# One rotary table with the factor 1/8 in Exp, six probability buffers, and a new order of all steps

### What does this kernel compute?

```python
q = q * c + _rot_half(q) * sn            # 16 query heads of 64
k = k * c + _rot_half(k) * sn            # 4 key heads, each shared by 4 query heads
scores = einsum('bhqd,bhkd->bhqk', q, k) / sqrt(64)
scores = scores + causal_bias
attn = softmax(scores, axis=-1)
out = einsum('bhqk,bhkd->bhqd', attn, v)
x = x + out @ wo
x = x + moe(rms(x))                      # 8 experts, the best 2 of each token count
```

### What does the change do?

The rotary table is held once, without the factor 1/8 for the queries, and the factor is the scale of Exp. The row maximum that is subtracted inside the scores is then that of the unscaled scores. The buffers of probabilities go from four to six. Every entry of the table of places, but for a few, is new; the kinds and the number of the steps are the same. Some of the entries are shown.

```diff
-SBUFS, PBUFS = 2, 4
+SBUFS, PBUFS = 2, 6
+HEAD_SCALE = 0.125
...
-        "query_weights_high": (81,),
+        "query_weights_high": (51,),
...
-        "weights4_low": (226,),
+        "weights4_low": (247,),
-        "weights4_high": (221,),
-        "scale_weights3": (66, 107, 109),
+        "weights4_high": (132,),
+        "scale_weights3": (66, 72, 85),
...
-        "binades3": (138, 141, 143),
+        "binades3": (138, 141, 167),
-        "round_weights3": (180, 189, 200),
+        "round_weights3": (181, 190, 202),
...
-        "keys_low": (14, 225),
+        "keys_low": (14, 235),
-        "quantise_input3": (247, 294),
+        "quantise_input3": (254, 295),
...
-        rope = sb("rope", [P, 4, SEQ])
+        rope = sb("rope", [P, 2, SEQ])
...
-            return rope[:, 2 * (j == KEYS) + part, half_cols(h)]
+            return rope[:, part, half_cols(h)]
...
-                nc.scalar.activation(probs_block[:, b % PBUFS, :], bank[2 + b % SBUFS], ACT.Exp).then_inc(block_exp, 1)
+                nc.scalar.activation(probs_block[:, b % PBUFS, :], bank[2 + b % SBUFS], ACT.Exp, scale=HEAD_SCALE).then_inc(block_exp, 1)
...
-    rope = np.stack([cos * np.float32(0.125), sin * np.float32(0.125), cos, sin], axis=1).astype(np.float32)
+    rope = np.stack([cos, sin], axis=1).astype(np.float32)
...
-        m["rope_own"] = rope[:, 0:2, own]
+        m["rope_own"] = rope[:, :, own]
```

More of the change, by code:

```diff
@@ L410 @@
 PLACES = {
[L411 to L418, removed]
-        "context_low": (1, 166),
-        "x_low": (12, 23, 90, 117, 129, 164, 308, 360),
@@ L421 @@
-        "constants": (42,),
-        "keys_low": (14, 225),
[L423 to L430, removed]
@@ L431 @@
-        "context_probs": (39, 41, 44, 48, 51, 62, 64, 69, 73, 79, 329, 333, 337, 347, 352, 387, 396, 398, 403, 413),
-        "context_values": (43, 52, 54, 57, 63, 71, 78, 82, 84, 85, 332, 336, 338, 351, 354, 404, 410, 412, 420, 424),
-        "mean": (19,),
+        "masks": (5, 299),
+        "context_high": (0, 130),
+        "ln_stats": (2, 9, 81, 101, 114, 151, 233, 286, 298, 349, 367, 459),
+        "ln_rsqrt": (3, 11, 83, 105, 118, 152, 246, 288, 300, 352, 368, 480),
+        "keys_high": (7, 237),
@@ new lines @@
+        "ln_norm": (4, 15, 86, 108, 123, 154, 251, 292, 303, 354, 370, 531),
+        "x_high": (8, 19, 91, 113, 128, 163, 307, 357),
+        "ln_features": (6, 18, 89, 111, 127, 157, 304, 356),
+        "context_low": (1, 166),
+        "x_low": (10, 20, 93, 117, 131, 164, 308, 359),
+        "constants": (45,),
+        "keys_low": (14, 235),
+        "context_rows": (13, 21, 30, 53, 315, 323, 366, 371),
+        "spread": (16, 23, 28, 191, 220, 222),
+        "context_max": (17, 24, 48, 55, 321, 325, 369, 375),
@@ new lines @@
+        "maxima_out": (29, 60, 330, 379),
+        "place": (25, 27, 31, 200, 226, 228),
+        "maxima": (26, 58, 329, 378),
+        "context_scores": (35, 36, 39, 42, 46, 62, 63, 65, 69, 76, 331, 332, 334, 343, 347, 383, 390, 392, 399, 403),
+        "absolute_sums": (12,),
+        "context_probs": (37, 40, 43, 47, 50, 64, 68, 74, 75, 78, 333, 335, 337, 346, 351, 387, 396, 398, 406, 422),
+        "context_values": (49, 54, 56, 59, 61, 71, 79, 82, 84, 87, 336, 338, 339, 350, 353, 405, 409, 411, 415, 429),
@@ L434 @@
+        "mean": (22,),
         "mean_scale": (32,),
-        "context_normal": (67, 88, 356, 439),
-        "context_features": (72, 94, 361, 443),
-        "context_turn": (70, 91, 359, 442),
-        "query_weights_high": (81,),
+        "context_normal": (67, 88, 355, 438),
+        "context_features": (73, 96, 360, 445),
+        "context_turn": (70, 92, 358, 442),
+        "query_weights_high": (51,),
         "absolute_max3": (33,),
-        "stage_out": (74, 96, 105, 145, 224, 278, 295, 346, 363, 447),
@@ L441 @@
-        "values_of2": (87, 100),
-        "add": (76, 99, 112, 147, 233, 282, 297, 349, 366, 459),
+        "stage_out": (77, 95, 107, 146, 224, 279, 296, 345, 362, 447),
+        "values_of2": (90, 103),
+        "add": (80, 99, 112, 148, 231, 284, 297, 348, 365, 456),
         "ternary": (34, 38),
[L444 to L449, removed]
@@ L450 @@
-        "scales3": (58,),
-        "relu": (97, 102, 122, 125),
[39 rows of a table removed]
[L491 to L499, removed]
[5 rows of a table removed]
-        "rotate": (384, 391, 392, 411, 414, 423, 425, 441, 450, 485, 471, 487, 584, 575, 588, 613, 623, 651, 644, 717, 728,
[4 rows of a table removed]
@@ L510 @@
-        "rope": (388, 394, 401, 415, 421, 426, 431, 457, 465, 489, 483, 497, 589, 579, 595, 617, 654, 661, 646, 721, 736, 743,
[4 rows of a table removed]
-        "high": (395, 405, 408, 422, 435, 445, 453, 467, 475, 503, 512, 526, 604, 596, 599, 655, 665, 671, 663, 729, 745, 771,
[4 rows of a table removed]
-        "ones_beside_values": (400,),
-        "low": (397, 409, 417, 428, 444, 455, 477, 481, 498, 519, 525, 553, 636, 610, 630, 658, 674, 676, 680, 738, 764, 774,
[4 rows of a table removed]
-        "values_out": (463, 432, 606, 740, 830, 976, 1172, 1259, 1335, 1489, 1712, 1786, 1847, 1979, 2028, 2022),
@@ L527 @@
-        "rows": (419, 427, 434, 437, 449, 460, 466, 472, 495, 500, 509, 511, 531, 533, 546, 550, 677, 684, 690, 698, 708, 718,
[5 rows of a table removed]
-        "max": (430, 433, 436, 448, 462, 470, 492, 494, 501, 505, 515, 517, 537, 545, 549, 556, 681, 687, 694, 702, 712, 724,
[5 rows of a table removed]
-        "shift": (440, 451, 480, 506, 514, 522, 551, 561, 691, 707, 731, 758, 798, 841, 858, 883, 921, 928, 938, 967, 992,
-        998, 1012, 1022, 1198, 1233, 1248, 1273, 1309, 1345, 1378, 1395, 1414, 1441, 1481, 1484, 1503, 1516, 1532, 1542, 1716,
@@ L541 @@
-        1732, 1756, 1793, 1825, 1843, 1864, 1884, 2040, 2073, 2098, 2122),
-        "block": (452, 454, 469, 479, 482, 518, 520, 524, 527, 558, 559, 567, 693, 695, 706, 711, 715, 723, 726, 735, 755,
[6 rows of a table removed]
-        "probs": (458, 461, 476, 484, 490, 521, 523, 529, 535, 563, 570, 572, 697, 700, 710, 714, 719, 727, 742, 752, 761,
[6 rows of a table removed]
-        "select_x": (569,),
-        "values": (486, 488, 491, 504, 507, 536, 540, 542, 554, 573, 576, 577, 701, 704, 733, 744, 747, 751, 753, 772, 775,
[6 rows of a table removed]
-        "normalise": (496, 508, 510, 541, 557, 562, 578, 582, 756, 759, 807, 860, 863, 892, 923, 925, 965, 966, 994, 997,
@@ L565 @@
-        1023, 1025, 1039, 1041, 1250, 1305, 1318, 1346, 1381, 1383, 1423, 1444, 1472, 1475, 1518, 1522, 1541, 1544, 1557,
-        1559, 1761, 1768, 1814, 1862, 1866, 1892, 1908, 1913, 2097, 2100, 2133, 2141),
-        "turn": (499, 513, 516, 544, 564, 566, 583, 585, 765, 766, 827, 869, 871, 902, 931, 934, 973, 982, 999, 1003, 1026,
-        1030, 1042, 1043, 1266, 1320, 1324, 1360, 1388, 1403, 1427, 1450, 1490, 1495, 1526, 1528, 1545, 1548, 1560, 1562,
-        1772, 1781, 1828, 1868, 1872, 1895, 1915, 1917, 2101, 2115, 2140, 2143),
@@ L570 @@
-        "out": (502, 532, 538, 547, 568, 574, 586, 587, 768, 769, 829, 873, 875, 913, 936, 939, 978, 985, 1010, 1014, 1031,
-        1033, 1045, 1046, 1270, 1322, 1326, 1374, 1406, 1408, 1455, 1463, 1494, 1499, 1530, 1533, 1549, 1552, 1565, 1566,
-        1780, 1783, 1830, 1875, 1879, 1904, 1918, 1919, 2104, 2121, 2142, 2145),
-        "w_high": (493, 594, 560, 592, 528, 615, 548, 590, 1075, 1080, 1090, 1112, 1120, 1115, 1122, 1129, 1595, 1605, 1610,
-        1615, 1625, 1641, 1639, 1651),
-        "wo": (591, 961, 1050, 1474, 1567, 1922),
@@ L576 @@
-        "add_attn": (602, 977, 1056, 1487, 1571, 1927),
-        "w_low": (600, 598, 593, 597, 638, 642, 607, 634, 1102, 1088, 1106, 1116, 1127, 1121, 1137, 1133, 1604, 1618, 1620,
-        1644, 1628, 1647, 1655, 1653),
-        "route": (614, 1044, 1076, 1558, 1590, 1932, 2154),
-        "top": (619, 1047, 1081, 1561, 1594, 1934, 2155),
[3 rows of a table removed]
-        "silu": (625, 629, 635, 645, 650, 660, 678, 683, 1051, 1052, 1059, 1069, 1074, 1083, 1095, 1097, 1111, 1118, 1131,
-        1139, 1152, 1158, 1181, 1188, 1568, 1574, 1579, 1588, 1592, 1603, 1608, 1617, 1627, 1634, 1643, 1657, 1669, 1676,
@@ L586 @@
-        1693, 1702, 1937, 1940, 1945, 1954, 1957, 1965, 1971, 1975),
-        "gate": (628, 632, 641, 647, 656, 666, 682, 685, 1053, 1054, 1064, 1072, 1077, 1085, 1098, 1099, 1113, 1125, 1135,
-        1142, 1154, 1167, 1189, 1193, 1569, 1576, 1585, 1589, 1598, 1607, 1614, 1621, 1630, 1637, 1649, 1664, 1674, 1682,
-        1704, 1707, 1939, 1942, 1947, 1955, 1962, 1969, 1972, 1977),
-        "top_exp": (622, 1049, 1089, 1564, 1599, 1950, 2156),
-        "down": (633, 637, 648, 659, 667, 670, 686, 688, 1058, 1061, 1073, 1082, 1084, 1096, 1100, 1103, 1124, 1128, 1138,
@@ L592 @@
-        1157, 1161, 1170, 1199, 1203, 1577, 1581, 1593, 1596, 1606, 1616, 1619, 1626, 1632, 1646, 1658, 1675, 1681, 1687,
-        1709, 1711, 1944, 1946, 1956, 1964, 1966, 1973, 1978, 1981),
-        "blend": (626, 1065, 1093, 1580, 1600, 1951, 2157),
```

(80 more changed lines are left out.)

### What did one profiled run look like?

One profiled execution on the slowest core, in us unless ns is written; L12 is line 12 of the kernel. 1 busy time (PEld: TensorE's weight loads), 2 busy tenths in 40 slices (PEclk: granted clock), 3 DMA queues, 4 the chain that ended last, 5 costly groups with the idle time before them and its releaser, 6 DMA issues.

```text
span 681.4 us, 16044 instructions; the slowest of 8 cores (678.4 to 681.5 us)
## 1 busy us (share of the span) xinstructions
PE 612.3 (90%) x5871; PEld 523.4 (77%) x5871; DVE 523.5 (77%) x1432; ACT 339.1 (50%) x741; POOL 275.3 (40%) x387
## 2 busy tenths in 40 slices
PE   3998798468898899999999999999999999789888
PEld 2897675337677798889899888889998879557768
DVE  5556786877899999998479999976999745785553
ACT  2233446014456645767435776753576623264331
POOL 6613381211386425675203576750056340351000
PEclk9999999799989999999999999999999999999999
DMA  7500000001024100001031100001401013700320
GB/s 197 144 1 1 0 2 1 0 0 72 31 60 157 29 1 15 16 2 33 1 123 65 42 3 15 3 32 53 136 28 29 1 33 106 246 21 2 98 89 5
DMA packets 13286, 32.31 MB, mean 47 GB/s; under 512 B 2917, under 2 KB 6143, under 8 KB 13082
## 3 DMA queue, kind: packets, MB, share of 16 engines
q1 hardware_dynamic: 13210, 31.28, 15.1%
HBM read 31.21 MB, written 0.07 MB: 46 GB/s over the span
## 4 chain that ended last, share of the span: by engine, by line
PE 66%; DVE 20%; issue 6%; ACT 4%; POOL 3%; DMA 1%; SPq 0%; DVEq 0%; POOLq 0%; ACTq 0%
PE psum L1631 9%; PE psum L1698 5%; PE psum L1599 5%; PE psum L1569 5%; PE psum L1289 5%; PE psum L1606 4%; PE psum L1291 4%; PE psum L1290 4%; PE psum L1724 3%; PE psum L1658 3%; DVE q_parts L2486 2%; DVE negmax L2498 2%; PE psum L1712 2%; PE psum L1639 1%; PE psum L1603 1%
## 5 line engine op out<-in xcount | busy, mean ns | idle before, releaser
L1975 ACT ACTIVATE probs_block<-psum 128x512 f32<-128x512 f32 x136 | 79.1, 600 | 57.6 <-PE psum L1606 49.2
L2498 DVE TENSOR_REDUCE negmax<-psum 128x2 f32<-128x1024 f32 (+3 forms) x104 | 87.0, 847 | 10.1 <-PE psum L1579 4.9
L1239 POOL TENSOR_TENSOR q_shift<-ident,negmax 64x256 fp32r<-64x256 f32 x104 | 67.9, 653 | 60.2 <-issue 27.2
L1226 POOL TENSOR_TENSOR rot_sin<-rot_sin,rope 128x256 f32<-128x256 f32 x80 | 61.7, 771 | 68.4 <-DVE rot_sin L2471 67.2
L1631 PEld LDWEIGHTS psum<-v_ones,probs_block 128*64 128x64 f32 x2176 | 67.4, 138 | 10.7 <-issue 7.0
L1631 PE MATMUL psum<-v_ones,probs_block 128*64 128x65 f32 x2176 | 74.0, 224 | 0.2 <-ACT big L1981 0.2
L1227 POOL TENSOR_TENSOR rot_cos<-rot_cos,rot_sin 128x256 f32<-128x256 f32 (+1 forms) x88 | 64.8, 736 | 6.9
L2486 DVE TENSOR_TENSOR q_parts<-rot_cos,q_parts 64x256 fp32r<-64x256 f32 (+1 forms) x112 | 61.1, 545 | 3.7 <-ACT q_parts L1967 1.1
L1599 PE MATMUL psum<-q_parts,k_high 128*128 128x512 f32 x136 | 59.9, 441 | 0.9 <-ACT probs_block L1975 0.7
L1569 PE MATMUL psum<-k_high,q_parts 128*128 128x512 f32 (+3 forms) x208 | 55.5, 350 | 5.2 <-DVE negmax L2498 4.7
L1606 PE MATMUL psum<-q_shift,k_low 128*128 128x512 f32 x136 | 57.1, 420 | 0.3 <-POOL q_shift L1239 0.2
(11 more groups left out here) (385 smaller groups left out, 1561.5 us busy)
## 6 DMA issues: line engine op xcount, KB each, us to landing
stream<-in_expert_w SPq DMA_DIRECT2D x32, 384.0 KB, 3.6
stream<-in_expert_w SPq DMA_DIRECT2D x8, 768.0 KB, 6.8
aw<-in_attn_w SPq DMA_DIRECT2D x16, 224.0 KB, 2.6
wo_sb<-in_wo SPq DMA_DIRECT2D x4, 512.0 KB, 3.3
rope<-in_rope SPq DMA_DIRECT2D x1, 1024.0 KB, 6.0
nv_space<-in_nvw SPq DMA_DIRECT2D x1, 768.0 KB, 10.4
work<-in_l1wq SPq DMA_DIRECT2D x1, 512.0 KB
work<-in_l1wk SPq DMA_DIRECT2D x1, 512.0 KB
```

Of the source, the lines that this page charges most:

```text
L1239: ins = pool.tensor_tensor(q_shift[HD:P, g, :, cols], ident[mine, mine].unsqueeze(1).broadcast_to([HD, HPG, HD]), negmax[mine, i % 3, :].u ...
L1975: nc.scalar.activation(probs_block[:, b % PBUFS, :], bank[2 + b % SBUFS], ACT.Exp).then_inc(block_exp, 1)
L2498: nc.vector.tensor_reduce(negmax[:, i % 3, 2 * pair:2 * pair + 2], scores, AX.X, ALU.max, negate=True).then_inc(max_done, 1)
```

### How fast was the old version?

| | |
|---|---|
| time, median of 3 | 683.78 us (683.37 to 685.0) |
| the profiled execution's own time | 683.41 us |
| its span on the slowest core | 681.4 us |
| TensorE matmul busy | 612.3 us, 90% |
| TensorE weight load busy | 523.4 us, 77% |
| VectorE busy | 523.5 us, 77% |
| ScalarE busy | 339.1 us, 50% |
| GpSimd busy | 275.3 us, 40% |
| chain that ended last | PE 66%, DVE 20%, issue 6%, ACT 4%, POOL 3% |

### Faster or slower?

The kernel now needs 1.5% more time.

The changed kernel takes 696.02 us against 684.35 us before, timed beside each other; the ratio is 1.0152 with a 95% interval of 1.0134 to 1.0171, or 10.4 us more on 684.35. The prediction was 681.0 us with a range of 673 to 689.

A forecast was written before the change was run, and what follows sets the result against it. The tensor engine was taken as the limit in the attention and expert stages, with room in the first 200 us; 0.5 us from buffers plus 2.3 us from order gave 683.8 - 2.8 = 681.0 us, range 673 to 689 us.

The forecast's parts named there:

- The factor 1/8 as a scale of Exp costs nothing: Moving the factor from the table into the Exp that runs anyway, 597 ns each, adds no instruction: 0 us expected.
- The smaller table gives nothing: The rotary table, 512 KB smaller, is read only after the setup stages: 0 us expected.
- Six buffers are worth at most 0.7 us: ScalarE's 6.8 us wait for readers goes; only TensorE's 0.7 us wait for probabilities can gain; 0.5 us entered the sum.
- It can only shift the waits: The new order of steps takes no work away, so only waits, mainly in the first 200 us, can change.
- a tenth of 23.1 us is won: Of TensorE's waits for normed tokens (13.8 us) and quantised input (9.3 us), the new order was guessed to win 2.3 us.
- the move of the keys and weights to places 235 to 247: Read as later stages' work moving away from the quantised chain, just ahead of the input's quantising; supported the 2.3 us guess.
- Nothing moves in the dense stages: In the attention and expert stages TensorE is busy 49.78 of 50 us (500 to 550 us), so no gain there.
- The way to the slower side: Misplaced row maxima or similar steps, about 0.85 us each, at ten of 52 sweeps cost 8.5 us; slower: chance 0.22.
- The lower clock: A lower clock after a new gap ahead of the attention would also slow the kernel; no size given.

### Why was the prediction wrong?

**The main cause.** The loss of 10.4 us (ratio 1.0152) comes from the new order of the steps: with the old order and all the rest of the change the kernel took as long as before (ratio 1.0004, 0.9989 to 1.0019). The new order with the old table and four buffers was not run, so that the rest costs nothing is shown with the old order only. The loss is made half in the setup stages (their new order alone: ratio 1.0074, 5.1 us) and half in the decoder layers (theirs alone: 1.0087, 6.0 us). In the setup the greater part has one place: three steps of a later stage, two products of keys and a low part of weights, now stand on VectorE and GpSimd between the statistics and the norm that feeds the 4-bit network. With these three put back, and the rest of the setup's new order kept, some 3 of the 5.1 us were won (ratio 1.0074 down to 1.0031). About 2 us of lag stand already at 30 us, in the changed kernel (2.0 us) as with the three steps put back (1.8 us), which is about what is left; the step behind it was not isolated. In the decoder layers I can say where, not which step: in the run with only their order new the lag grows by some 2.5 us between 190 and 257 us and by about 1 us near 570 us. Another 2.5 us came there behind 665 us, where in the profile of that run the granted clock was 0.81 for 20 us and more on six of the cores; the changed kernel's own trace has no such stretch, so the even split of the loss may be partly luck. No single step of the decoder was isolated; that stays open.

**The factor 1/8 as a scale of Exp costs nothing.** Right: Exp takes 598 ns against 597, and the run with the old order shows no change.

**The smaller table gives nothing.** Right: 0.5 MB less is read, and the run with the old order is level with before.

**Six buffers are worth at most 0.7 us.** Right in kind: ScalarE's wait of 6.8 us for the readers is gone, and none of it reached the end; ScalarE was not the limit. I put 0.5 us into the sum, and TensorE's own wait for probabilities went from 0.7 to 1.1 us.

**"It can only shift the waits", and a tenth of 23.1 us is won.** This is the step that failed. I summed TensorE's waits for the normed tokens (13.8 us) and for what I called the quantised input (9.3 us) and took a tenth as gain from the better order. Both rows were misread. Of the 13.8 us, 10.6 us are the time ahead of TensorE's first matmul, not a stop between 100 and 146 us; and the row of 9.3 us waits for `hq_bf`, the quantised hidden values. The two did shrink, to 20.4 us, by 2.7 us, near the 2.3 us forecast, but that was luck: 1.7 us of it is an earlier first matmul, and by 12 us into the kernel a longer wait for the low part of the tokens (2.1 us in place of 0.5) had taken it back. And two rows are not the sum of the waits: TensorE's idle time as a whole went from 69.1 to 73.3 us on the slowest core, for waits that had been small or absent before. And shifting waits is not free of work: the matmuls' busy time rose by 8.4 us at the same count (9.0 us in the mean of the cores), since the half clock fell on dense stretches: 7.6 of the 9.0 us are time at the half clock. I had also read the diff the wrong way, and here lies the part of the loss that has one place. I took the move of the keys and weights to places 235 to 247 as one away from the chain, and the same sentence said that they stand just ahead of the quantising. The places to compare were those of the chain itself, the statistics at 233 and the norm at 251: the steps had moved into it, and the time from the statistics to the norm went from 1.58 to 3.84 us.

**Nothing moves in the dense stages.** Nearly right: from 257 to 538 us the lag grows by 0.4 us only.

**The way to the slower side, 692 us by row maxima out of place.** I had given 692 us to row maxima that come a step too early or too late at ten sweeps. The time was near, the mechanism was not, so that was luck: TensorE's wait for row maxima rose from 4.7 to 5.1 us, 0.4 us in place of 8.5. The lower clock, which I named behind it without a price, took part. Averaged over cores the half clock's possible cost rose from 12.0 to 19.7 us, and that part of it in which TensorE was busy from 8.0 to 15.6 us. What it really cost is not settled. Among the cores of the changed kernel a core with 1 us more of possible cost is about 0.5 us longer, which by estimate makes some 3.5 of the 10 us, though such a comparison shows no cause; and with 32 idle matmuls that kept TensorE at work in two waits, one core ran at a mean clock of 0.990 and was still 6.7 us longer than before, while the kernel's time stayed (ratio 1.0162). In part a slow matmul hides behind other engines: when the 32 products took 6.56 in place of 3.84 us, TensorE did not wait behind them for the quantised hidden values, for which it had waited 4.18 us before, and the lag fell from 7.6 to 4.2 us. In part it does not: VectorE waited 3.54 us for the same products on that core, and had not waited before. With 8 idle matmuls ahead of them they took 3.84 us again and the lag at 130 us fell by 2.7 us, yet the kernel's time did not (ratio 1.0174). How many microseconds are the clock's stays open, between nearly none and the 7.6 us by which the busy time at the half clock grew.

**The range.** 673 to 689 us assumed that a new order is about neutral. One chain lengthened by three steps took some 3 us of the setup's half, and could have been read from the two tables of places. The decoder's half was not traced to any step, and I do not know whether it could have been read beforehand.

### What carries over to other kernels?

When all steps are laid out anew, do not judge by the rows that wait longest now; take each serial chain that TensorE waits for, find its first and last step in the new order, and list what now stands between them on each of its engines, the one that computes the reciprocal root too. A wait of ScalarE that ended up on no TensorE wait was worth nothing when removed (6.8 us gone, ratio 1.0004). A wait that shortens is a gain only if the next one does not grow by as much: compare the start of a later instruction, not the wait. Split a difference into idle time and busy time at equal counts first: busy time that grew at the same number of matmuls was here nearly all time at the half clock (7.6 of 9.0 us), and the gain from a cure was smaller than the time it showed.

### What did the runs show of the hardware?

- The 128x128 subtraction of `l2wq_low` on VectorE took 0.28 us with GpSimd in a small operation and 2.40 us when it started with a 2.26 us product on GpSimd; the 128x1232 product took 2.76 us when it started 0.8 us after GpSimd's, and 1.41 us in the run with 8 idle matmuls, where it started after GpSimd's product had ended. In turn GpSimd's 128x2 addition took 1.41 us beside VectorE's product and 0.22 us without. The Trainium skill (SBUF — State Buffer, section "SBUF: two separate sides") says that a VectorE operation with two SBUF inputs and a GpSimd operation that reads SBUF exclude each other from a shared port pair for a whole instruction; the rows agree, both ways.
- On core 0 of the changed kernel the clock fell to half at 115.5 us, behind a stretch from 98 us on whose longest single idle time was 1.8 us. In the run with the setup's new order alone the eight cores with one program fell at different times (113 to 118 us) and for different lengths (3.4 to 13.7 us), with spans from 681.7 to 688.3 us. The slowest core sets the time, so such a spread is a cost in itself.
- The same 32 products took 3.84 us at full and 6.56 us at mostly half clock. In the run with the decoder's new order alone the granted clock was 0.81 for 20 us and more at the end of six cores.
